# The place of GpSimd's third pair of stores relative to its wait for the last sums

**Trace summary.** How to read it: one execution, slowest core, us unless ns; L and a number is a source line. 1 busy time by engine, 2 the same in 40 slices (tenths; PEclk the granted TensorE clock), 3 DMA queues, 4 the chain that set the end, 5 groups by cost and what they waited for, 6 DMA issues and landing times.

```text
span 111.4 us, 4153 instructions; the slowest of 8 cores (109.8 to 111.5 us)
## 1 busy us (share of the span) xinstructions
PE 96.8 (87%) x1603; PEld 89.5 (80%) x1603; DVE 80.9 (73%) x293; ACT 50.6 (45%) x121; POOL 69.0 (62%) x90
## 2 busy tenths in 40 slices
PE   6798688978999989989999999998999998897600
PEld 6685477957999989979999999987999998895500
DVE  0143999998879699998479899594658558557850
ACT  4024233354377435543482777461634655447120
POOL 0008865247359749892749748998655657484382
PEclk9999999999999999999999999999999999999985
DMA  3899617100111111101111101213111101121011
GB/s 63 129 265 238 212 23 197 43 6 0 27 32 24 42 28 41 38 0 41 26 39 38 35 15 35 46 21 85 33 32 42 26 17 41 30 53 32 0 62 44
DMA packets 14502, 6.15 MB, mean 55 GB/s; under 512 B 11146, under 2 KB 13838, under 8 KB 14478
## 3 DMA queue, kind: packets, MB, share of 16 engines
q1 hardware_dynamic: 14222, 5.31, 20.3%
q0 software_dynamic: 256, 0.52, 1.5%
HBM read 3.05 MB, written 0.52 MB: 32 GB/s over the span
## 4 chain that ended last, share of the span: by engine, by line
PE 51%; DVE 23%; issue 7%; DMA 6%; POOL 4%; SPq 3%; ACT 2%; POOLq 1%; DVEq 0%
PE Z L578 17%; DVE take L925 9%; PE Z L583 6%; PE PS L554 6%; PE PS L540 5%; PE PU L522 5%; DVE mrest L954 4%; DMA CB<-in_tables_bf_dram 3%; DMA ustack<-parts 3%; SPq L359 3%; POOL out_dram L843 2%; POOL mlo L814 2%; DVE junk L888 2%; PE Z L429 2%; PE PM L598 2%
## 5 line engine op out<-in xcount | busy, mean ns | idle before, releaser
L578 PE MATMUL Z<-parts,take 128*128 128x128 bf16 x528 | 48.6, 218 | 1.8 <-DMA ustack<-parts 0.8
L814 POOL TENSOR_TENSOR mlo<-mrest 128x512 bf16<-128x512 f32 x31 | 32.0, 1040 | 14.3 <-DVE mrest L954 13.6
L578 PEld LDWEIGHTS Z<-parts,take 128*128 128x128 bf16 x528 | 38.4, 102 | 2.8 <-issue 1.9
L695 ACT ACTIVATE m<-Z 128x512 f32<-128x512 f32 (+1 forms) x48 | 26.9, 560 | 28.4 <-PE Z L583 22.9
L583 PE MATMUL Z<-ustack,CB 99*128 99x128 bf16 x165 | 36.4, 220 | 0.0
L954 DVE SCALAR_TENSOR_TENSOR mrest<-Z,m 128x512 f32<-128x512 f32 x32 | 21.8, 681 | 3.9 <-ACT m L695 3.9
L925 DVE TENSOR_TENSOR take<-rank,CB 128x112 bf16<-128x112 bf16 (+9 forms) x88 | 20.9, 300 | 0.0
L808 POOL TENSOR_TENSOR parts<-uvrest,parts 128x256 bf16<-128x256 f32 x16 | 10.8, 677 | 10.5 <-ACT parts L681 10.4
L540 PE MATMUL PS<-W,m 128*128 128x20 f32 (+1 forms) x96 | 16.4, 250 | 0.1
L583 PEld LDWEIGHTS Z<-ustack,CB 99*128 99x128 bf16 x165 | 15.9, 96 | 0.0
L540 PEld LDWEIGHTS PS<-W,m 128*128 128x128 f32 x96 | 14.7, 191 | 0.8 <-issue 0.4
(11 more groups left out here) (96 smaller groups left out, 158.0 us busy)
## 6 DMA issues: line engine op xcount, KB each, us to landing
ustack<-parts SPq DMA_DIRECT2D x90, 24.0 KB, 1.9
CB<-in_tables_bf_dram SPq DMA_DIRECT2D x3, 352.0 KB, 5.6
adj_in<-in_adj_turned_dram SPq DMA_DIRECT2D x2, 128.0 KB, 3.6
x_in<-in_x_dram SPq DMA_DIRECT2D x2, 128.0 KB, 4.6
w1T<-in_w_turned_dram SPq DMA_DIRECT2D x1, 256.0 KB, 5.0
adj_in<-in_adj_turned_dram SPq DMA_DIRECT2D x1, 256.0 KB, 4.3
x_in<-in_x_dram SPq DMA_DIRECT2D x1, 256.0 KB, 4.6
CF<-in_tables_f_dram SPq DMA_DIRECT2D x1, 187.0 KB, 5.3
```

Source lines behind the costliest of these rows:

```text
L578: mm(o, take[:, g, 128 * t:128 * t + 128], parts[:, s, p, D:2 * D], start=(p == 0), stop=False)
L695: nc.scalar.activation(m[:, k % 2, tiles, :], Z[q][:, 0:tiles.stop - tiles.start, :], ACT.Relu).then_inc(m_ok[q], 1)
L814: P.tensor_tensor(mlo[:, k % 2, tiles, :], rest, top(rest), ALU.subtract).then_inc(mlo_ok[q], 1)
```

**Old kernel.**

| | before |
|---|---|
| median time of 3 runs | 113.36 us (113.19 to 115.03) |
| profiled execution, its time | 113.3 us |
| its span on the slowest core (core 6) | 111.5 us |
| spans of the eight cores | 109.8 to 111.5 us |
| TensorE busy | 96.8 us (87%) |
| VectorE busy | 80.9 us (73%) |
| GpSimd busy | 69.0 us (62%) |
| ScalarE busy | 50.6 us (45%) |
| eight indirect stores on GpSimd | 8.2 us, 1027 ns mean |

**Computes.**

```python
h = node_feats
for l in range(2):
    wi, wj = w1[l][:, :d], w1[l][:, d:]
    ai = jnp.einsum('bnd,od->bno', h, wi)
    aj = jnp.einsum('bnd,od->bno', h, wj)
    m = jax.nn.relu(ai[:, :, None, :] + aj[:, None, :, :] + b1[l])
    m = jnp.einsum('bijd,od->bijo', m, w2[l]) + b2[l]
    m = m * adj_mask[..., None]
    h = h + m.sum(axis=2)
return _layernorm(x + h, axis=-1)
```

**Modification.** The third entry of the list pool_store goes from 98 to 95. With 48 units, 95 is the second half of the last unit, so the two stores of graphs 4 and 5 now stand in GpSimd's queue ahead of its wait for the sums of the last turn, and behind its last subtraction (mlo). The instructions, their number and their own waits stay the same.

```diff
     out=[57, 86, 92, 102, 107],
-    pool_store=[60, 90, 98, 99, 104],
+    pool_store=[60, 90, 95, 99, 104],
 )
```

**Estimate beforehand.** TensorE was taken to bound the kernel, at 87% of the span, with the change acting behind its last sums. The forecast was 113.36 less 0.16, which is 113.2 us, with a range of 112.8 to 113.6.

**After the run.** The kernel now needs 0.75% more time.

| | before | after |
|---|---|---|
| median time, 22 runs each | 113.75 us (112.98 to 115.73) | 114.6 us (113.68 to 115.66) |
| ratio to before, 95% interval | | 1.0075 (1.0056 to 1.0094) |
| profiled execution, its time | 113.3 us | 114.51 us |
| its slowest core, span | core 6, 111.5 us | core 1, 112.6 us |
| TensorE busy | 96.8 us (87%) | 95.7 us (85%) |

What follows compares the result with a forecast made beforehand.

Steps and rivals of the forecast that it cites:

- Nothing but the wait holds them back: Third pair's two stores on GpSimd: outputs ready at 101.66 us, last subtraction done at 102.47, so only the wait delays them.
- The stores start near 102.8 and 104.0 us, right behind the subtraction: The two moved stores on GpSimd: they follow its last subtraction after a 0.31 us gap, leaving GpSimd free by about 105.0.
- The last output is ready at 107.84 us as before: Last graph's norm: its data come only at 107.84 us (107.43 plus 0.41), so the last store starts at about 108.14.
- The seventh graph's store starts 0.3 us behind its output: Second-last store on GpSimd: output ready at 106.11 us, so it runs from about 106.4 to 107.4, not from 107.03.
- A gain of 0.16 us at the last store: Last store on GpSimd: starts at about 108.14 us instead of 108.30; transfer and ending behind it stay as they are.
- The way to the other side: Moved stores across VectorE's last subtraction (0.69 us): if either is held up, the end comes 0.7 us later, about 113.9 us.

**Why the prediction was wrong.**

The prediction was 113.2 us, from 0.16 us gained at the end; the time was 114.6 us against 113.75, slower by 0.75%.

The main cause of the outcome: on cores 0 to 3, TensorE's signal for the last sums, on which VectorE's last reduce waits, came 0.8 to 1.2 us late beside the two moved indirect stores of GpSimd, which now fell on these sums. On core 1 of the changed kernel the last sum ended at 104.38 us, its semaphore (the signal) was raised at 105.59 and VectorE's reduce started at 105.62; before the change these were 104.17, 104.19 and 104.21. Every step behind it is moved by that. Over cores 0 to 3, the time from the last sum to the end of the span went from 7.07 to 8.10 us in the profiled executions. These 1.03 us are 0.96 us more between the last sum and the reduce, 0.12 us less from the reduce to the last store, and 0.19 us more from the last store to the end, which was not followed; the measured loss is 0.85 us (0.64 to 1.07). A second measurement of the same pair of kernels had the same late signal and a loss of 0.47% (0.05 to 0.9). What shows that it is the stores: the time from the last sum to the reduce was 0.99 us on cores 0 to 3 of the changed kernel and 0.04 us with both stores left out and the wait in place. It was 0.04 us with one of them ahead of the wait, and 0.44 us with the same one delayed by one subtraction of 1.03 us, so that it fell on the last sum. With the two as plain instead of indirect stores at the place of the change it was 0.04 us, but GpSimd had issued these 1.0 to 1.1 us before the last sum ended. What in a store holds the signal stays open.

**"Nothing but the wait holds them back"** was true and too little. It asked whether the stores could start earlier, and not whom they would meet there. The wait kept GpSimd's stores off the last sums.

**The stores start near 102.8 and 104.0 us, right behind the subtraction.** Right to 0.15 us: on core 1 the first started 0.16 us behind its end, where 0.31 us was reckoned, and the second 1.26 us behind the first.

**The last output is ready at 107.84 us as before.** This is the step that failed. The last store was to go out 0.16 us earlier because the last output would be ready when it was before; the sum took the last sums, and when they are signalled, as fixed, and put at nothing what two stores beside them do. On core 1 the last output was ready at 109.08 us instead of 107.56. Yet the kernel before showed the effect, on cores whose rows the prediction did not use. Core 0, GpSimd's and VectorE's timelines, at the pair of stores of graphs 2 and 3, which GpSimd issued there from 98.01 to 100.26 us (GpSimd's two lines first):

```profile
98.01 0.98 POOL L843 DMA_INDIRECT out_dram<-outs,row_of  x1 [0.15 <-issue]
99.30 0.96 POOL L843 DMA_INDIRECT out_dram<-outs,row_of  x1 [0.30 <-issue]
```

```profile
101.08 0.41 DVE L966 TENSOR_REDUCE sT<-PS 128x80 f32<-128x240 f32 x1 [0.64 <-PE PS L554]
```

The sums it waits for were signalled 1.11 us late. Cores 0 to 3 all have such a delay of 0.8 to 1.4 us at this pair, and cores 4 to 7 none. The prediction's rows came from core 6, the slowest of that execution and a core of the half that is spared.

**The seventh graph's store starts 0.3 us behind its output.** It took longer: on core 6 of the changed kernel, where nothing was held, that output was ready at 104.55 us (104.06 plus 0.49) and the store started at 105.32, 0.77 us later. The gap of 0.3 us was read between stores that stood back to back. Behind a wait for another engine it is longer, so the second-last store still leads the last by 1.26 us.

**A gain of 0.16 us at the last store.** The size was about right where nothing was held, but by luck: on cores 4 to 7 the last store started 3.89 us behind the reduce (3.87 to 3.90) against 4.01 us before (3.95 to 4.06), 0.12 us. The prediction had the last store wait for the last output. It did not; these are GpSimd's last two stores and VectorE's last output on core 6 of the changed kernel:

```profile
105.32 0.96 POOL L843 DMA_INDIRECT out_dram<-outs,row_of  x1 [2.07 <-issue]
106.58 0.96 POOL L843 DMA_INDIRECT out_dram<-outs,row_of  x1 [0.30 <-issue]
```

```profile
105.67 0.41 DVE L1014 TENSOR_SCALAR outs<-PM,meanvar,rstd 128x128 f32<-128x128 f32 x1
```

The output was ready at 106.08 us, 0.50 us before the last store started; what bound that store was its predecessor, which ended 0.30 us ahead of it, as in the kernel before. Nor did it show in the time: with the pair left out altogether the kernel took 0.9995 of the time before (0.9951 to 1.0039).

**The way to the other side.** It named a collision of the two stores with VectorE's last subtraction, which would bring the end 0.7 us later. The sign and nearly the size were the measured ones, by coincidence; the mechanism was not: the subtraction took 0.69 us before and after on core 1. The Trainium skill ("SBUF — State Buffer", section "SBUF: two separate sides") tells of a lock between VectorE and GpSimd on a shared pair of ports: a VectorE instruction with two SBUF inputs and a GpSimd instruction that reads SBUF exclude each other. The runs agree in the main: when GpSimd did a further subtraction that overlapped VectorE's by 0.34 us (on core 1), VectorE's took 0.89 us instead of 0.69; where the overlap was 0.56 us, 1.11 us. So all but 0.14 us of the overlap was added. Beside the stores it stayed at 0.69 us. The same section says that TensorE and ScalarE never wait on anyone on the engines' side of SBUF. The runs here have TensorE's signal late by up to 1.2 us beside GpSimd's stores; they do not tell whether SBUF has a part in it.

**What to carry to other kernels.**

A wait that looks idle may keep two engines apart: before work is moved into its shadow, look up, for this kind of instruction elsewhere in the same trace, what the others do while it runs. Here that was one line, a reduce idle for TensorE's sums beside the earlier stores. Look at every core and not only at the slowest: the cost stood on one half of the chip, the rows that were read on the other, and the time is that of the slowest core. And first ask what the moved work can give back: here the stores moved by about 2 us, and even without them the kernel was not measurably faster.

**What the runs showed of the hardware.**

- Beside GpSimd's indirect stores, TensorE's semaphores can be raised late on cores 0 to 3: at the last sums by 0.84 to 1.22 us with two stores in a row, by 0.35 to 0.49 us with a single one. Not at every moment: in the changed kernel a signal that fell 0.4 to 0.7 us behind the start of the first moved store was on time (0.01 us) on all four cores. ScalarE's signal, where it was looked at, is not held: on core 1 of the changed kernel ScalarE's root ended at 104.42 us, within the hold, and was signalled at 104.43. In all eight profiled executions cores 4 to 7 show nothing at their last sums.
- A transfer alone does not hold: one loaded the DMA engines to 98% while a sum was signalled on time. For a single store the hold ended 0.1 to 0.2 us behind GpSimd's instruction, ahead of its transfer. For the moved pair it ended 0.6 to 1.0 us behind the second instruction, and there the second transfer was just starting, running or had just ended. Why it is longer there, and why only half of the cores have it, was not tried and stays open.
- TensorE's records look as if it ran on. In the kernel before, core 1, at the first pair of stores, four matmuls that raise semaphores start at 75.91, 76.24, 76.74 and 76.84 us, and their semaphores come at 77.69, 77.73, 77.86 and 77.92. Since ends of matmuls are modelled, the trace doesn't tell whether the work or only its signal was late. What it shows is how to find such a case: an engine idle for a matmul that had ended long before.
